# The gate product moved into the fourth tile, the LayerNorm roots moved behind the squares, and the third and fourth projections placed side by side

### Which function is being tuned?

```python
xn = layernorm(x)
q = rms_norm(xn @ Wq.T) * gain;  k = rms_norm(xn @ Wk.T);  v = xn @ Wv.T      # per head
g = sigmoid(xn @ Wg.T + bg)                                                    # one gate per head and token
scores = where(causal, q @ k.T / sqrt(128), -inf)                              # inside a chunk
y_in   = softmax(scores) @ v
# across chunks: y_cross = q @ state;  state = state * prod(g over the chunk) + k.T @ v
s = (y_in + y_cross) @ Wo.T
r = sigmoid(xr @ W_r.T);  k_act = relu(xk @ W_k.T) ** 2                        # xr, xk: mixes of xn with the token before
out = x + s * silu(r * (k_act @ W_v.T))
```

### What does the change do?

On PE, the product over the gates' logarithms moves from between two parts of the third tile into the fourth tile, behind its first two products and ahead of the turn; ACT's exponents of it move from the end of the third tile into the fourth. In every tile the fourth product moves ahead of attend. On ACT, the squares of the first two products now stand one behind the other, ahead of the copies of the turned softmax, and norm_stage behind both. In the part before the first sequence the statistics and the normalization of the second sequence come earlier, and the copies of its transposed input later.

```diff
@@ -546,12 +546,15 @@
 
                     if nxt:
                         project(np_, nj, job(s, j, 1), (1,))
+                    if j == NT - 1 and not last_s:
+                        gate_stage(s + 1)
                     if not nxt:
                         pe.wait_ge(proj_read, v_jobs(s, j))
                     if g > 0:
                         turn((j + 1) % 2, g - 1)
                     if nxt:
                         project(np_, nj, job(s, j, 2), (2,))
+                        project(np_, nj, job(s, j, 3), (3,))
                     if j > 0 and nxt:
                         attend(s, par, j - 1)
                     elif j == 0 and s > 0:
@@ -560,8 +563,6 @@
                         v_stage(s)
                     if j == 2 and not last_s:
                         z_stage(s + 1, 1 - par)
-                    if nxt:
-                        project(np_, nj, job(s, j, 3), (3,))
 
                     for half in range(2):
                         if j in PE_MASKS:
@@ -606,8 +607,6 @@
                         make_v(0)
                         increment(s, j, 0)
                         make_v(1)
-                        if j == 2 and not last_s:
-                            gate_stage(s + 1)
                         increment(s, j, 1)
                     elif nxt:
                         cross(s, j, 0)
@@ -751,14 +750,13 @@
             act.activation(factorsT[0][:, :], MI[0:NR, 0:P], ACT.Copy).then_inc(factorsT_ready, 1)
             setup_hi_stage(10)
             xn_hi_stage(0, 0)
+            norm_stage(1)
+            xn_stage(1, 1)
             act.wait_ge(proj_read, HEAD_P)
             p_stage(0, 0, range(HB, H), HEAD_P)
             mix_stage(0, 0)
             for i in range(2):
                 v_stage(0, H + 4 + i, i, 0)
-            norm_stage(1)
-            xn_stage(1, 1)
-            xT_stage(1, 1)
 
             def attT_stage(b, g):
                 for half in range(2):
@@ -772,14 +770,17 @@
                     g = s * NT + j
                     nxt = not (last_s and j == NT - 1)
                     nb = (j + 1) % 2
+                    if nxt:
+                        squares(nb, job(s, j, 0), 0)
+                        squares(nb, job(s, j, 0), 1)
+                    if g > 0:
+                        attT_stage(nb, g - 1)
                     if j == 1 and s + 2 < NSEQ:
                         norm_stage(s + 2)
-                    if nxt:
-                        squares(nb, job(s, j, 0), 0)
-                    if g > 0:
-                        attT_stage(nb, g - 1)
-                    if nxt:
-                        squares(nb, job(s, j, 0), 1)
+                    if s == 0 and j == 0:
+                        xT_stage(1, 1)
+                    if j == NT - 1 and not last_s:
+                        decay_stage(s + 1, 1 - par)
                     if j < NT - 1:
                         v_hi_stage(s, j)
                     elif not last_s:
@@ -831,8 +832,6 @@
                         k_stage(s)
                     if j == 1:
                         f_stage(s)
-                    if j == 2 and not last_s:
-                        decay_stage(s + 1, 1 - par)
                     if j == NT - 1:
                         take_p(2)
                         take_p(3)
@@ -979,16 +978,17 @@
             setup_stage(5)
             setup_stage(6)
             gate_stage(0)
-            for n in range(7, 11):
-                setup_stage(n)
+            setup_stage(7)
+            setup_stage(8)
+            norm_stats(1)
+            setup_stage(9)
+            setup_stage(10)
+            shift_stage(1)
             dve.wait_ge(proj_read, 4)
             for h in range(HB):
                 dve.wait_ge(proj_filled, 5 + h)
                 dve.tensor_copy(p_raw[0][:, h, :], PJ[h % 2][:, :]).then_inc(proj_read, 1)
             mix_stage(0, 0)
-            norm_stats(1)
-            shift_stage(1)
-            xlo_stage(1, 1)
 
             def run(s, par, last_s):
                 first = s == 0
@@ -1004,6 +1004,8 @@
                         dve.tensor_tensor(p_q[b][:, hs, :], p_raw[par][:, hs, j * P:(j + 1) * P],
                                           factors[b][:, hs, :], ALU.mult).then_inc(pq_ready, 1)
 
+                    if first and j == 0:
+                        xlo_stage(1, 1)
                     if j == 0 and not first:
                         dve.wait_ge(av_done, g)
                         dve.wait_ge(g_ready, s)
```

### What did one profiled run look like?

The page is one execution under the profiler, slowest core; times in us unless marked ns, Lnnn a source line. Parts: engine busy times, 40 slices in busy tenths (PEclk is TensorE's granted clock), DMA queues, the critical chain, the costliest instruction groups (busy, mean ns, idle before and its releaser), DMA issues.

```text
span 1019.5 us, 17958 instructions
## 1 busy us (share of the span) xinstructions
PE 929.8 (91%) x5820; PEld 796.2 (78%) x5820; DVE 867.8 (85%) x1363; ACT 746.0 (73%) x3105; POOL 601.2 (59%) x526
## 2 busy tenths in 40 slices
PE   6799989999998999989999898999989999898996
PEld 5587878877877877878877777877878878787885
DVE  6489888889988889888888988789788898888896
ACT  5676777877786877777877777777768777786771
POOL 1274675756566564675646666565665756657573
PEclk9899999999999999999999999999999999999997
DMA  4122222123132132222222132131321222122131
GB/s 112 52 94 94 64 84 93 66 94 104 42 115 84 53 105 81 77 84 72 85 94 98 49 114 84 53 105 48 109 84 61 97 94 87 60 95 94 43 104 52
DMA packets 41004, 83.67 MB, mean 82 GB/s; under 512 B 3528, under 2 KB 32592, under 8 KB 32720
## 3 DMA queue, kind: packets, MB, share of 16 engines
q1 hardware_dynamic: 40912, 82.53, 23.5%
HBM read 77.80 MB, written 4.72 MB: 81 GB/s over the span
## 4 chain that ended last, share of the span: by engine, by line
PE 57%; DVE 29%; ACT 5%; DMA 3%; issue 2%; POOL 2%; POOLq 0%; ACTq 0%; DVEq 0%
PE PJ L430 22%; PE OUT L473 11%; PE SC L573 8%; PE OUT L481 5%; PE SC L461 4%; DVE own L1044 3%; DVE f_exp L917 3%; POOL att L1185 2%; DVE top L1042 2%; DVE f_exp L914 2%; DVE att L1047 2%; DVE own L1032 2%; DVE own L1038 2%; DMA factors<-factors_hbm 2%; DVE total L1051 2%
## 5 line engine op out<-in xcount | busy, mean ns | idle before, releaser
L718 ACT ACTIVATE wqk_in<-PJ 128x128 f32<-128x128 f32 x1008 | 267.9, 305 | 37.7 <-PE PJ L430 35.8
L718 ACT ACTIVATION_READ_ACCUMULATOR wqk_in<-PJ 128x1 f32 x1008 | 233.3, 237 | 0.0
L1185 POOL TENSOR_TENSOR att<-own,inv_total 64x512 f32<-64x512 f32 x64 | 95.0, 1484 | 202.7 <-DVE inv_total L1053 202.7
L430 PE MATMUL PJ<-w_hi,xT_hi 128*128 128x512 f32 x384 | 173.6, 452 | 20.2 <-ACT wqk_in L718 19.8
L430 PE MATMUL PJ<-w_lo,xT_hi 128*128 128x512 f32 x384 | 155.7, 405 | 0.0
L430 PE MATMUL PJ<-w_hi,xT_lo 128*128 128x512 f32 x384 | 154.9, 403 | 0.0
L1150 POOL TENSOR_TENSOR wo_in<-p_q,q_decay 128x512 f32<-128x512 f32 x96 | 120.9, 1278 | 51.1 <-DVE p_q L1004 51.1
L1161 POOL TENSOR_TENSOR v_lo<-wv_in,v_hi 128x512 fp32r<-128x512 f32 x96 | 123.5, 1307 | 26.5 <-ACT v_hi L670 26.5
L1004 DVE TENSOR_TENSOR p_q<-p_raw,factors 128x512 f32<-128x512 f32 x128 | 116.1, 947 | 19.0 <-DMA factors<-factors_hbm 18.4
L473 PEld LDWEIGHTS OUT<-vp,attT 128*128 128x128 f32 x1024 | 125.9, 194 | 6.4 <-DVE sg L1081 0.9
L573 PEld LDWEIGHTS SC<-xT,p_q 128*128 128x128 f32 x1024 | 125.6, 193 | 6.5
(11 more groups left out here) (151 smaller groups left out, 1977.7 us busy)
## 6 DMA issues: line engine op xcount, KB each, us to landing
factors<-factors_hbm SPq DMA_DIRECT2D x64, 1024.0 KB, 4.6
xs<-in_x SPq DMA_DIRECT2D x16, 256.0 KB, 5.0
y<-in_x SPq DMA_DIRECT2D x16, 256.0 KB, 2.8
out<-y SPq DMA_DIRECT2D x15, 256.0 KB, 5.6
factors_hbm<-factorsT SPq DMA_DIRECT2D x64, 8.0 KB, 1.3
wqk_in<-in_Wq SPq DMA_DIRECT2D x1, 512.0 KB, 4.2
wqk_in<-in_Wk SPq DMA_DIRECT2D x1, 512.0 KB, 4.3
wo_in<-in_Wo SPq DMA_DIRECT2D x1, 512.0 KB, 4.8
```

Of the source, the lines that this page charges most:

```text
L430: last = pe.matmul(pb[:, :], lhsT, rhs, start=(i == 0), stop=(i == len(hi_lo_pairs) - 1))
L718: last = act.activation(dst[:, k * HB + i, 0:D], PJ[(first_job + k) % 2][:, i * D:(i + 1) * D], ACT.Square, accum_out=ssq[b][:, k * HB + i ...
L1185: pool.tensor_tensor(att[b][CH:P, :, CH:P], own[b][CH:P, :, :], inv_total[b][CH:P, :].rearrange("p (h o) -> p h o", o=1) .broadcast_to([CH ...
```

### How fast was the old version?

| what | before |
|---|---|
| median of 3 runs | 1019.89 us (1019.02 to 1022.35) |
| the profiled execution, its own time | 1021.28 us |
| span of the profiled execution | 1019.5 us |
| mean granted clock of PE | 0.974 of full speed |
| PE matmuls busy | 929.8 us (91%) |
| DVE busy | 867.8 us (85%) |
| ACT busy | 746.0 us (73%) |
| POOL busy | 601.2 us (59%) |
| PE's wait for the transposed input's source (MI L387 <- ACT xn L648) | 5.5 us, once, before the first sequence |
| PE's wait for POOL's softmax part (SC L461 <- POOL att L1185) | 12.4 us, 18 times, longest 2.8 us |
| on the chain of waits, second tile of a sequence | DVE mean_var until 546.25, ACT ln_var at 546.28, rstd at 546.61, squares from 546.81, PE PJ from 547.89 |

### What happened to the run time?

New time over old: 1.0163, so slower.

The changed kernel took 1037.9 us in the median of 4 runs (1033.89 to 1041.49), the kernel before 1021.12 us beside it. The ratio is 1.0163 with a 95% interval of 1.0118 to 1.0208: slower by 1.6%. The profiled execution took 1037.36 us with a span of 1035.6 us, and its mean granted clock is 0.959 of full speed (before 0.974). PE is busy for 947.8 us, 18 us more than before with the same 5820 matmuls; ACT and POOL have not grown (743.2 and 598.4 us).

The account below looks back on a forecast made before the run. The prediction took PE, busy 91% of the span, to bound the kernel where the change acts. It summed 1019.9 - 19 (roots) - 3 (start) + about 5 (knock-on waits) to 1003 us, range 982 to 1017.

Parts of the forecast that it names:

- the gate's wait would mostly move: PE, third to fourth tile: the 35.7 us wait for the gates' logarithms mostly reappears at the turn, waiting for POOL's softmax part.
- I count nothing for the gate, with minus 1 to plus 1 us per sequence: Fourth tile's turn on PE: gains at most some 1.2 us, about 0.5 after later gate inputs; counted as nothing.
- the slow stretch behind the wait: PE after the gate's wait: six matmuls took 2.00 us instead of 2 times 0.70, expected behind the new wait too.
- The way to the other side: Third tile: later gate inputs stretch DVE's chain, turn waits 1.5 us per sequence longer, near 1024 us; chance of slower 0.11.
- The roots, about 19 us: Second tile: ACT's two roots placed behind the squares end PE's 19.8 us wait, saving 14 times 1.4 us.
- The start, 3 to 4 us: Before the first sequence: 3 to 4 us of PE's 5.5 us wait come back; the sum counts 3.
- the side-by-side products add no wait: PE's products in every tile: no added wait seen, as squares of the second product finish before the fourth needs its bank.

### Why was the prediction wrong?

**The main cause.** The change puts the fourth product ahead of attend, and so also ahead of the small product of the gate inputs in the third tile, which DVE is waiting for. That one delay makes the kernel slower: everything that DVE hands out behind it comes 1.0 us later, PE waits about as much longer in every sequence, and in the changed kernel more of what follows that wait runs at the lower clock. With nothing but these two products exchanged in the kernel before, it took 1037.95 us beside 1020.17 us, ratio 1.0191 (1.0147 to 1.0236). With the fourth products of the changed kernel put back it took 1020.23 us instead of 1037.9 us, and with only the gate inputs moved ahead of attend 968.54 us.

**How 0.7 us becomes 2.14 us per sequence.** The gate inputs reach DVE 0.70 us later in the third tile. DVE's second instruction on them, z_neg, then lasts 1.14 us in the median instead of 0.60, as it ends with an instruction of POOL and now meets a later one. A shorter mask step (0.86 us instead of 1.11) gives some of that back, and POOL's part of the softmax comes 1.0 us later. It is this meeting that costs: in one of 15 sequences of the kernel with the two products exchanged POOL's instruction began 0.2 us later, z_neg took 0.19 us with the inputs just as late, and PE waited 2.30 us for the gates' logarithms, as before, and not 3.3. In the changed kernel PE waits for POOL: ahead of the fourth tile's turn 1.82 us for v, whose copy stands on ACT behind the softmax's exponents, and 1.59 us for POOL, together 3.41 us per sequence, against 2.29 us before. Behind that wait the granted clock is 0.56 to 0.57 of full speed, nearly all of it the lower level of 1.2 GHz, for 3.9 to 7.1 us in two sequences that were looked at. With 17 unread matmuls per sequence put into the waits of the changed kernel, the turn came no earlier, the clock stayed at 1.00, the distance from the fourth tile's turn to the next was 14.39 us instead of 16.37, and the time 1006.55 us, though PE had more to do. So the lower clock takes 15 times 1.98 us, about 30 us, of the changed kernel. The kernel before lost some 0.8 us per sequence to it (third and fourth tile 31.81 us in the mean, where 16.6 and 14.4 us are the distances without it). Of the 2.14 us, 1.0 is therefore the later chain and the rest, nearly 1.2, more time at the lower clock, as PE's busy time also shows, 18 us more for the same 5820 matmuls.

That the exchange of the two products alone gave the same time as the whole change is a coincidence. It lost 1.09 us per sequence in these two tiles, nearly all by the longer wait, with a mean clock of 0.975 (before 0.974), and gained nothing elsewhere; the whole change lost 2.14 us and gained some 16 us by the roots and the start. Why the clock fell in 10 of 15 sequences there, with waits of 3.23 us, and in all 15 of the changed kernel, and in 14 with the gate product alone put back into the third tile of the changed kernel and waits of 3.22 us, no run isolates.

The Trainium skill (TensorE: Matmul & The Clock Gate, section What's actually happening) says that the lower level is the default and that activity of the array releases it; the run with the added matmuls agrees, 1.00 against 0.56.

**That the gate's wait would mostly move: right.** The prediction had it reappear at the turn. With the gate product alone moved, a sequence's waits were 2.41 us against 2.29 us, and the kernel took 1018.27 us, ratio 0.9966 (0.9944 to 0.9988). The wait for v, which is the first part of it, had not been foreseen.

**"I count nothing for the gate, with minus 1 to plus 1 us per sequence": the step that failed.** Third and fourth tile together lost 2.14 us per sequence, 32 us in all, and this term alone is nearly the whole distance from the 1003 us that were predicted to the 1037.9 us measured. The prediction let the turn of the fourth tile gain at most some 1.2 us (its own rows give 517.33 less 515.94, 1.39 us), saw that the gate inputs would come up to 0.7 us late, and kept about 0.5 us of gain. Two things were wrong in that. It carried the 0.7 us through DVE's chain unchanged, but the end of the chain came 1.0 us later, and the changed kernel's turn 0.19 us later in place of 0.5 us earlier. And it counted the slow stretch behind the wait as the same before and after. Before, the distance from the third tile's turn to the fourth's was 17.8 to 17.9 us in 9 of 15 sequences, 16.6 in five and 17.1 in one, so the slow stretch was not in every sequence; after, the distance behind the fourth tile's turn was longer than 14.6 us in 15 of 15. The way to the other side that the prediction named, later gate inputs and a longer wait at the slow pace, was this one, with 1.5 us per sequence and 1024 us; it was under-sized and given too small a chance.

**The roots, about 19 us: right in kind, too large.** With the LayerNorm's roots behind the squares on ACT, PE's wait for the squares was to vanish. It went from 19.8 to 0.5 us, but the distance from the second tile's turn to the third's shrank by only 0.81 us per sequence, 12 us in all: PE meets POOL's part of the softmax there, and that wait grew from 0.55 to 0.75 us in the mean. The rest, some 0.3 us per sequence, is seen as longer steps from matmul to matmul, mostly in the products, and is not isolated.

**The start, 3 to 4 us: right.** Of the 5.5 us that PE waits ahead of the first sequence, 3 to 4 us were to come back. The first turn came at 49.27 us instead of 53.19, and that wait is gone. The size is rough: over five kernels with the new start the first turn came at 48.3 to 50.9 us, over three with the old one at 53.1 to 54.5.

**That the side-by-side products add no wait: wrong in effect.** The prediction saw that the squares would be done in time for the fourth product's bank, and they are: PE's wait for squares is 0.5 us in the whole run. But the fourth product delays what stood behind it, the gate inputs above all.

### What carries over to other kernels?

When work is pulled forward in one engine's order, look at what it overtakes, not only at what it waits for: a small product that another engine's chain starts from can be worth more early than a large one (here 968.54 us with it ahead, 1037.9 us behind). A wait that moves from one place to another is not neutral if it grows, since the time behind it can run at the lower clock; look at the granted clock of the stretch behind the wait as well as at the wait. And two engines that hold each other up lengthen a chain in steps, so the same delay of 0.7 us cost PE 1.0 us in most sequences and nothing in one, and an advance can give back more than it seems to hold.

### What did the runs show of the hardware?

DVE's z_neg on 128 by 32 elements took between 0.19 and 1.28 us over the runs, and in the third tiles that were looked at the longer ones ended with a POOL instruction that was under way. With the gate inputs and the fourth product exchanged in the kernel before, it started beside POOL's v_lo and took 1.1 to 1.2 us in 14 of 15 sequences; in the one where v_lo began 0.2 us later, behind the start of z_neg, it took 0.19 us. It goes the other way as well: f_exp on 128 by 512 took about 1.55 us where it began with or behind v_lo. Where the gate inputs stood ahead of attend, it began with the second half of POOL's wo_in and took 0.41 us in 11 sequences, with 1.32 us for that half, and 1.31 to 1.32 us in four, with 1.04 us for it. zb, which reads one operand from an accumulation bank, stayed at 0.18 to 0.19 us in every kernel. The Trainium skill (SBUF — State Buffer, section Who interferes with whom) says that a DVE instruction with two SBUF inputs contends with a GpSimd instruction that reads SBUF, and that tensor_scalar can contend too; these durations agree. No run took POOL's work away; that POOL holds DVE up rests on these coinciding times and on the sequence in which POOL came later by itself.

The other surprise is that 17 added matmuls per sequence made the changed kernel 31 us faster (1006.55 against 1037.9 us): with waits of 1.8 and 1.6 us, and 1.2 us of matmuls between them, the clock fell in all of 15 sequences, and with the waits filled in none.
